# Rebuilding both ends of a decoder layer: weights, x, clearing, last scatters and the first expert's rows

**Trace summary.** How to read it: one execution, slowest core, us unless ns; L and a number is a source line. 1 busy time by engine, 2 the same in 40 slices (tenths; PEclk the granted TensorE clock), 3 DMA queues, 4 the chain that set the end, 5 groups by cost and what they waited for, 6 DMA issues and landing times. The chain is left out here.

```text
span 1075.0 us, 25548 instructions
## 1 busy us (share of the span) xinstructions
PE 930.8 (87%) x9797; PEld 776.6 (72%) x9797; DVE 707.0 (66%) x1878; ACT 484.2 (45%) x835; POOL 430.5 (40%) x598
## 2 busy tenths in 40 slices
PE   2379899998999899999998642999999999999996
PEld 2256777777777677777776421888888889898886
DVE  7247788887888778888887521656555555546553
ACT  2134555555555555656555211443434433334342
POOL 4011213233335334434433552427354454545372
PEclk8589999999999999999999755999999999999999
DMA  9723525444354444535444511316060605244232
GB/s 312 284 56 60 89 56 95 76 80 99 91 105 94 87 95 95 103 78 104 89 84 73 172 46 48 111 28 157 1 157 5 152 10 147 39 117 104 53 36 24
DMA packets 182067, 99.72 MB, mean 93 GB/s; under 512 B 137587, under 2 KB 176824, under 8 KB 180817
## 3 DMA queue, kind: packets, MB, share of 16 engines
q1 hardware_dynamic: 160464, 75.30, 29.7%
q0 software_dynamic: 12288, 14.69, 7.8%
q10 hardware_dynamic: 9216, 8.39, 2.4%
HBM read 37.41 MB, written 29.62 MB: 62 GB/s over the span
## 5 line engine op out<-in xcount | busy, mean ns | idle before, releaser
L1027 PE MATMUL o_bank<-w_hi,g_hi 128*128 128x256 f32 x512 | 150.6, 294 | 11.3 <-DVE g_lo L1135 11.3
L1055 ACT ACTIVATE act_out<-h_bank,b_now 128x512 f32<-128x512 f32 x128 | 87.3, 689 | 151.9 <-PE h_bank L1010 135.2
L1027 PE MATMUL o_bank<-w_hi,g_lo 128*128 128x256 f32 x512 | 146.3, 286 | 0.0
L1027 PE MATMUL o_bank<-w_lo,g_hi 128*128 128x256 f32 x512 | 146.2, 286 | 0.0
L1096 POOL TENSOR_TENSOR w_lo<-w_raw,w_hi 128x2048 fp32r<-128x2048 f32 x15 | 69.1, 4607 | 142.5 <-ACT w_hi L1068 79.5
L1133 DVE CAST g_hi<-act_out 128x512 fp32r<-128x512 f32 x128 | 87.2, 681 | 49.7 <-ACT act_out L1055 49.5
L1107 POOL DMA_INDIRECT out<-yw,token x64 | 104.7, 1636 | 16.3 <-issue 16.1
L1027 PEld LDWEIGHTS o_bank<-w_hi,g_hi 128*128 128x128 f32 x512 | 98.6, 193 | 16.3 <-DVE g_lo L1135 16.2
L1158 DVE TENSOR_TENSOR y<-o_bank,b_t 128x256 f32<-128x256 f32 x64 | 27.2, 425 | 118.2 <-PE o_bank L1027 118.0
L1010 PE MATMUL h_bank<-xT_hi,w_hi 128*128 128x512 f32 x256 | 101.9, 398 | 2.6 <-issue 2.6
L718 POOL TENSOR_TENSOR rot<-rope 128x512 f32<-128x512 f32 x32 | 40.7, 1272 | 152.7 <-DVE rope L587 152.7
(11 more groups left out here) (206 smaller groups left out, 2350.5 us busy)
## 6 DMA issues: line engine op xcount, KB each, us to landing
w_raw<-in_L_ffn_W SPq DMA_DIRECT2D x16, 1024.0 KB, 8.1
expert_rows<-r_xn SPq DMA_DIRECT2D x8, 1040.0 KB, 17.5
rows<-expert_rows SPq DMA_DIRECT2D x16, 520.0 KB, 4.3
ctx_now<-in_ctx ACTq DMA_DIRECT2D x32, 128.0 KB, 2.7
out<-x_all ACTq DMA_DIRECT2D x32, 128.0 KB, 1.7
x_all<-in_x SPq DMA_DIRECT2D x1, 3968.0 KB, 16.1
expert_rows<-r_xn,r_sidx POOLq DMA_INDIRECT x64, 2.5
b_t<-in_L_ffn_b SPq DMA_DIRECT2D x1, 1024.0 KB, 10.7
```

Source lines behind the costliest of these rows:

```text
L1027: mm = pe.matmul(o_bank[r % 2][:, 0:DIM], l[:, m, r * P:(r + 1) * P], w[:, m, :], start=k == 0, stop=k == 3 * MT - 1)
L1055: a.activation(act_out[m % 2][:], h_bank[m % 4][:], ACT.Gelu, bias=b1_now[:, m:m + 1]).then_inc(gelu_s, 1)
```

**Starting point.**

| what | value |
|---|---|
| time, median of 3 (lowest to highest) | 1078.07 us (1077.76 to 1081.34) |
| the profiled execution's own time | 1077.96 us |
| its span | 1075.0 us |
| PE, DVE, ACT, POOL busy | 87%, 66%, 45%, 40% of the span |
| mean granted TensorE clock | 0.941 |
| PE busy from 300 to 320 us | 18.77 of 20.00 us |
| PE busy from 0 to 30 us; 30 to 47 us | 6.64 us; 5.67 us |
| PE busy from 600 to 668 us | 24.11 us (11.99, 9.59 and 2.53 in its three parts) |

**Task.**

```python
def layernorm(x): return (x - mean(x)) / sqrt(var(x) + 1e-5)
def fake_quant_w(w):                       # per output row, int8 steps
    scale = maximum(max(abs(w), axis=1) / 127, EPS)
    return clip(round(w / scale), -127, 127) * scale
def self_attn(x):                          # x [32, 128, 256], 16 heads of 16
    q, k, v = (heads(x @ fake_quant_w(w).T + b) for w, b in qkv)
    return merge(softmax(q @ k.T * 0.25) @ v) @ fake_quant_w(wp).T + bp
def cross_attn(x, ctx):                    # plain weights, rope on q and k
    q, k, v = heads(rope(x @ Wq.T)), heads(rope(ctx @ Wk.T)), heads(ctx @ Wv.T)
    return merge(softmax(q @ k.T * 0.25) @ v) @ Wo.T
def moe(x):                                # 4096 tokens, 8 experts, top 2, 1024 slots each
    topv, topi = top_k(x @ Wr + br, 2); gates = softmax(topv)
    # token goes to slot (expert, rank among that expert's tokens), dropped from rank 1024 on
    xg = xpad[buf]; h = gelu(xg @ W1 + b1); out = h @ W2 + b2
    return zeros.at[buf].add(out * gate)
x = x + self_attn(layernorm(x))
x = x + cross_attn(layernorm(x), ctx)
x = x + moe(layernorm(x))
```

**Change tried.**

- Weights: only the two that project q and k are quantized and turned ahead of the first projection; the others follow at stages of the first turns. Cross weights arrive already turned from the host and are split by ScalarE and GpSimd. The quantizing uses one operation less per weight.
- Constants: GpSimd makes the identity first and the rest behind the first norm; VectorE clears the tiles.
- x comes in nine pieces. The first two go on SyncE's queue, the others and the clearing of the slots on ScalarE's, one clearing a turn.
- The first expert's weights are loaded in turn 26 of ScalarE's list; w1 is split by ScalarE and VectorE ahead of the last routing stages, the high part of w2 behind the turns. Their tiles take the place of x, whose image rows have been stored by then.
- Groups of 4, 2 and 1 images scatter two images a turn, before one.
- SyncE waits for all scatters in the attention block and loads the first expert's rows there.

```diff
+def scattered_in(i):
+    g = GROUP_OF[i]
+    k = i - GROUP_END[g] - 1 + GROUPS[g]
+    return GROUP_END[g] + (k if GROUPS[g] == GROUPS[0] else k // 2)
 def instances(stage, b):
     if stage in GROUPED:
         return [g for g, end in enumerate(GROUP_END) if end == b]
     if stage == "scatter":
-        return [i for i in range(BATCH) if GROUP_END[GROUP_OF[i]] + (i - GROUP_END[GROUP_OF[i]] - 1 + GROUPS[GROUP_OF[i]]) == b]
+        return [i for i in range(BATCH) if scattered_in(i) == b]
...
+        def load_weights(sp):
             s_w1, s_w2, s_b1, s_b2 = loaded
             sp.dma_start(w1_raw, W1[0].rearrange("(j c) n -> c j n", c=P)).then_inc(s_w1, 16)
             sp.dma_start(b1_rows[:], b1.rearrange("e (m p) -> (e m) p", p=P)).then_inc(s_b1, 16)
             sp.dma_start(w2_raw, W2[0].rearrange("(m c) n -> c m n", c=P)).then_inc(s_w2, 16)
             sp.dma_start(b2_t[:], b2.rearrange("(a e) d -> a e d", a=1).broadcast_to([P, EXPERTS, DIM])).then_inc(s_b2, 16)
...
+        def load_rows(sp):
+            for h in range(2):
+                start = h * (CAP // 2)
+                sp.dma_start(expert_rows[h][:], xg[start:start + CAP // 2, :].rearrange("(t p) d -> p t d", p=P)).then_inc(s_rows[h], 16)
+        def act_first(a, s_kept):
+            a.wait_ge(loaded[0], 16)
+            a.wait_ge(s_kept[0], 16 * 8)
+            a.activation(flat[0], w1_raw.rearrange("p j n -> p (j n)"), ACT.Copy).then_inc(split[0], 1)
+        def act_second(a, s_kept, s_b1T, b1_turned):
+            a.wait_ge(loaded[1], 16)
+            a.wait_ge(s_kept[2], 16 * 8)
+            a.activation(flat[2], w2_raw.rearrange("p m n -> p (m n)"), ACT.Copy).then_inc(split[2], 1)
+            a.wait_ge(s_b1T, 1)
+            a.activation(b1_t[:], b1_turned, ACT.Copy).then_inc(s_b1t, 1)
+        def dve_first(d, s_kept):
+            d.wait_ge(split[0], 1)
+            d.wait_ge(s_kept[1], 16 * 8)
+            d.tensor_tensor(flat[1], w1_raw.rearrange("p j n -> p (j n)"), flat[0].bitcast(F32), ALU.subtract).then_inc(split[1], 1)
+        def pe_first(pe, bank, s_b1T):
+            pe.wait_ge(loaded[2], 16)
+            n = EXPERTS * HIDDEN // P
+            pe.transpose(bank[:, 0:n], b1_rows[:], ident[0:n, 0:n]).then_inc(s_b1T, 1)
...
+        def load_x(sp, i):
+            lo, hi = X_CHUNKS[i]
+            if i > 1:
+                sp.wait_ge(s_x[i % 2], 16 * (i // 2))
+            sp.dma_start(x_all[:, lo:hi, :], x[lo:hi].rearrange("b s d -> s b d")).then_inc(s_x[i % 2], 16)
+        def zero_rows(sp, i):
+            if i == 0:
+                sp.wait_ge(s_zeros, 1)
+            sp.dma_start(xg[i * CAP:(i + 1) * CAP, :].rearrange("(p r) d -> p (r d)", p=P),
+                         empty[:].rearrange("p r d -> p (r d)")).then_inc(s_zero, 16)
         @block.sync
         def _(sp):
-            sp.dma_start(x_all[:, 0:1, :], x[0:1].rearrange("b s d -> s b d")).then_inc(s_first, 16)
+            load_x(sp, 0)
             for i, w in enumerate((*w_self, *w_cross)):
...
+                if i < 4:
+                    sp.dma_start(w_raw[i], w.rearrange("(j o) c -> o j c", o=P)).then_inc(s_w[i], 16)
+                elif i < 7:
+                    sp.dma_start(w_raw[i], w).then_inc(s_w[i], 16)
+                else:
+                    sp.dma_start(w_out["c"], w).then_inc(s_w[i], 16)
+            load_x(sp, 1)
             turns(sp, SP_ORDER, sp_layer, None)
-            sp.wait_ge(s_wT, 8)
-            load_first(sp)
-            sp.wait_ge(s_kept, 16 * BATCH)
+            for g, m in enumerate(GROUPS):
+                sp.wait_ge(s_scat[g], m * TOPK * 16)
+            load_rows(sp)
+            for k in s_kept:
+                sp.wait_ge(k, 16 * 8)
         @block.gpsimd
         def _(e):
             ch = Chain(e, pool_chain, pool_spare)
...
+            e.memset(ident[:], 0.0)
             e.memset(low_row[:], -1.0)
...
+            ch.link(e.memset(eps[:], LN_EPS))
             e.affine_select(out=low_row[:], in_=low_row[:], compare_op=ALU.not_equal, fill=0.0, base=0,
                             pattern=[[0, 1]], channel_multiplier=1)
...
+            e.affine_select(out=ident[:], in_=ident[:], compare_op=ALU.not_equal, fill=1.0, base=0,
+                            pattern=[[-1, P]], channel_multiplier=1).then_inc(s_ident, 1)
             e.memset(minus_half[:], -0.5)
             e.memset(minus_one[:], -1.0)
-            e.memset(R["total"][:, 0, :], 0.0)
             e.memset(one[:], 1.0)
-            e.memset(eps[:], LN_EPS)
-            e.memset(pool_spare[:], 0.0)
-            for s in "ac":
+            ch.link(e.memset(pool_spare[:], 0.0))
+            def constants():
+                e.memset(identb[:], 0.0)
+                e.memset(before[:], 1.0)
+                e.iota(first_token[:], pattern=[[SEQ, BATCH]], base=0, channel_multiplier=1)
+                e.iota(iota8_int[:], pattern=[[1, EXPERTS]], base=0, channel_multiplier=0)
+                ch.link(e.memset(sel_head[:], 0.0))
+                e.affine_select(out=identb[:], in_=identb[:], compare_op=ALU.not_equal, fill=1.0, base=0,
+                                pattern=[[-1, P]], channel_multiplier=1)
+                e.affine_select(out=before[:], in_=before[:], compare_op=ALU.is_gt, fill=0.0, base=0,
+                                pattern=[[1, P]], channel_multiplier=-1)
+                for off in (0, P // 2):
+                    ch.link(e.affine_select(out=sel_head[:], in_=sel_head[:], compare_op=ALU.not_equal, fill=1.0, base=-off,
+                                            pattern=[[-1, HALF], [0, P]], channel_multiplier=1))
+                e.tensor_copy(iota8[:], iota8_int[:])
+                e.tensor_copy(token_of[:], first_token[:])
+                e.memset(R["total"][:, 0, :], 0.0)
+                ch.link(e.iota(empty_token[:], pattern=[[1, CAP // P]], base=TOKENS, channel_multiplier=CAP // P))
+                e.memset(onesb[:], 1.0).then_inc(s_consts, 1)
+            def empty_tokens():
+                e.wait_ge(s_dve, 1)
+                e.tensor_copy(empty[:, :, TOKEN], empty_token[:]).then_inc(s_zeros, 1)
+            def cross_low():
+                for k in range(3):
+                    e.wait_ge(s_chi, k + 1)
+                    e.tensor_tensor(w_lo["c"][:, :, k, :], w_raw[4 + k], w_hi["c"][:, :, k, :].bitcast(F32),
+                                    ALU.subtract).then_inc(s_clo, 1)
+            turns(e, POOL_ORDER, pool_layer, pool_route, ch, {("a", "norm", 1): [constants], ("a", "norm", 3): [empty_tokens], ("c", "norm", 0): [cross_low]})
+            for g, m in enumerate(GROUPS):
+                e.wait_ge(s_scat[g], m * TOPK * 16)
+        @block.scalar
+        def _(e):
+            for i, w in enumerate(b_self):
+                e.dma_start(bias_raw[:, i, :], w.rearrange("(a d) -> a d", a=1).broadcast_to([2, DIM])).then_inc(s_bias, 16)
+            e.dma_start(cos_t, rope_cos).then_inc(s_const, 16)
+            e.dma_start(sin_t, rope_sin).then_inc(s_const, 16)
+            e.dma_start(wr_t[:], Wr.rearrange("(j c) e -> c j e", c=P)).then_inc(s_const, 16)
+            e.dma_start(br_t[:], br.rearrange("(a e) -> a e", a=1).broadcast_to([P, EXPERTS])).then_inc(s_const, 16)
+            def high(k):
+                e.wait_ge(s_wT, k + 1)
+                dst = w_out["a"] if k == 3 else w_hi["a"][:, :, k, :]
+                e.activation(dst, banks4["c"][:, k, :].rearrange("p (j o) -> p j o", j=KT), ACT.Copy).then_inc(s_whi, 1)
+            def cross_high():
+                for k in range(3):
+                    e.wait_ge(s_w[4 + k], 16)
+                    e.activation(w_hi["c"][:, :, k, :], w_raw[4 + k], ACT.Copy).then_inc(s_chi, 1)
+            ahead = {("a", "split_qk", 0): [lambda: high(0), lambda: high(1)], ("a", "split_v", 0): [lambda: high(2), cross_high],
+                     ("a", "take_o", 0): [lambda: high(3)], ("c", "split_qk", 22): [lambda: load_weights(e)],
+                     ("r", "turned", 30): [lambda: act_first(e, s_kept)]}
+            for i in range(2, len(X_CHUNKS)):
+                ahead["a", "split_qk", 4 * i - 7] = [lambda i=i: load_x(e, i)]
+            for i in range(EXPERTS):
+                ahead["a", "split_v", 2 + i] = [lambda i=i: zero_rows(e, i)]
+            turns(e, ACT_ORDER, act_layer, act_route, ahead=ahead)
+            act_second(e, s_kept, s_b1T, score["c"][0][:, 0:EXPERTS * HIDDEN // P])
+        @block.vector
+        def _(e):
+            ch = Chain(e, dve_chain, dve_spare)
+            def clear(s):
                 t = T[s]
                 e.memset(t["qk"][:, :, :, PARTS - 1, :], 0.0)
                 e.memset(t["nm"][:], 0.0)
...
+                e.memset(t["v"][:, :, :, HDIM:], 1.0)
+            def clear_rest():
+                clear("c")
+                ch.link(e.memset(empty[:], 0.0))
+                e.memset(dve_spare[:, 0:1], 0.0).then_inc(s_dve, 1)
+            e.memset(dve_spare[:], 0.0)
+            e.memset(bias2[:].bitcast(F32), 0.0)
```

(142 more changed lines are left out.)

89 lines of the change are left out of this document (16 added, 73 removed).

**After the run.** Change in run time: +1.5%.

| what | before | after |
|---|---|---|
| time, median | 1078.48 us (1077.76 to 1081.34) | 1095.67 us (1093.17 to 1097.81) |
| ratio to before | 1 | 1.0154, 95% interval 1.0119 to 1.0188 |
| span of the profiled execution (its own time) | 1075.0 us (1077.96) | 1096.1 us (1097.81) |
| mean granted TensorE clock | 0.941 | 0.933 |

The change made the kernel 17 us slower, where 28 us less were forecast.

The account below looks back on a forecast made before the run. The prediction took TensorE to bound the middle (87% of the span) and chains of latency the two ends: 1078 us less 16 us at the start and 12 us at the end gives 1050 us, range 1042 to 1061 us.

Parts of the forecast that it names:

- Work pushed into the ramp gives back about 3 us: Start of the kernel: clearing of tiles and empty rows, cross weights and clearing traffic beside the transfers cost about 3 us.
- The way to the other side: Middle turns: spread clearings and x chunks delay each transposed transfer 3 us, 60 us lost, about 1110 us; slower: chance 0.03.
- The start: From launch to the first score matmuls: earlier projection and transfer, less work pushed there, worth 16 us.
- the transfer: Start of the kernel: the transfer of transposed q and k finds a nearly free queue, another 5 us gained.
- the first projection: Start of the kernel: two quantized weights suffice, so it comes near 18 us instead of 31.75 us, 14 us earlier.
- The 4 us allowed for GpSimd's constants: Start of the kernel: quantizing a weight on VectorE allowed 4 us instead of some 3 us, as GpSimd still builds constants.
- The last scatters: End of the kernel: two images fewer in GpSimd's queue behind the last route save about 5 us.
- The low part of w1: End of the kernel: the first expert's weights split inside the tail mostly find slack; no size given.
- The start of the expert block: Block start to first hidden matmul: 8.2 us becomes 4.6 us with rows loaded during the block change, 3.6 us less.
- The first expert's split of w2: Expert block: the split that held a VectorE cast for 4.44 us leaves the path, some 3 us more gained.
- the end: Last scatters, start of the expert block and split of w2 together, worth 12 us.

**Why the prediction was wrong.**

The main cause: the clearing of the expert slots, spread by the change over eight turns, is issued by ScalarE 0.2 us behind the transfer that transposes stream a's q and k. In those turns that transfer lands after 7.8 us in the median instead of 4.4 us, TensorE waits for it 23.6 us in all against 2.2 us, and its clock falls after the waits. Nine turns, seven of them with a clearing, take 181.8 us instead of 153.4 us. With the clearings issued on the same queue in the same turns, but 6.4 us or more behind that transfer, when it has landed, the nine turns take 157.0 us, 3.6 us more than before, and the kernel takes 1068.96 us instead of 1095.67 us. The kernel before the change, with this part alone, takes 1104.20 us instead of 1079.82 us.

- **"Work pushed into the ramp gives back about 3 us" was the step that failed.** It was to cover the clearing of tiles, the cross weights and the traffic of the spread clearings. For the first turns it held: 2.8 us of the gain at the first scores were gone by stream a's fourth transfer. But it counted the clearings' traffic as harmless, since the queues carry little in the middle (79 GB/s, the DMA engines busy for 0.43 of these nine turns), and the seven turns with a clearing took 27.4 us more. A mean over a turn says nothing of the moment: the transposing transfers sit in its first part, and the clearing was put exactly there. The deciding number would have been TensorE's slack for that transfer, about 0.5 us in the kernel before (issued at 90.95 us, first used at 95.85 us, with a median landing of 4.4 us), against a clearing of 1 MB that lands after 5.4 us.
- **The way to the other side was named: clearings and pieces of x delay each transposed transfer by 3 us in both streams over ten turns, 60 us lost and 1110 us, with a chance of 0.03 for slower.** That the transfer on TensorE's path gets late was right. The size was not: 27.4 us over the seven turns with a clearing, 3.9 us a turn, and all of it at stream a. TensorE did not wait for stream c's transfer in those turns (2.1 us before the change). The pieces of x took little part: with them in place and the clearings moved 3.6 us remain. This way was wrongly discounted by the queues' mean load.
- **The start: 16 us forecast, 9.8 us measured** (stream a's fourth transfer at 81.13 instead of 90.95 us; 12.6 us at the first scores, less what the ramp gave back, 2.8 us). Of the 12.6 us the transfer, which no longer stands behind x and the clearing, gave 5.6 us, with 5 us forecast; the first projection gave 7.0 us, with 14 us forecast. It was put near 18 us and came at 24.75 us. The step took quantizing to start as soon as its weights had landed; but in VectorE's list the statistics of image 1 stand ahead of it, and their x was now issued behind eight weights, so that VectorE stood 10.32 us. With that piece of x issued first the projection came at 17.68 us. The 4 us allowed for GpSimd's constants beside the quantizing were not seen, because they were over when it began; with x early, two groups took 1.20 and 1.19 us instead of 0.62 and 0.43 us, 1.3 us in all.
- **The load of the first expert's weights in turn 26 had no term in the sum.** 3 MB beside the transposing transfers made one of stream c take 11.1 us and that turn 26.6 us instead of 16.4 us. With these loads issued by SyncE behind its last such transfer the turn took 17.5 us and the kernel 1086.89 us.
- **The last scatters: 5 us forecast, 3.2 us measured.** The low part of w1 was said to find slack. It did not: while VectorE ran it for 2.29 us, a one-column operation of GpSimd that otherwise takes 0.2 us took 2.18 us, and the scatters behind it started some 2 us later. With those 2 us back the gain would be 5.2 us, an estimate from the two numbers; no run took the split of w1 out.
- **The start of the expert block: 3.6 us forecast, 3.7 us measured.** From the block's start to the first hidden matmul 8.2 us became 4.5 us, with 4.6 us forecast.
- **The first expert's split of w2: 3 us forecast, 1.8 us measured.** The cast that took 4.44 us takes 0.43 us, and from the first hidden matmul to the end of the span 1.8 us less pass; that the rest had been slack was not tried.

The Trainium skill, in "DMA: Bandwidth & Descriptors", section "Issuing engines are not separate DMA queues", says that transfers started by different engines run on the same 16 DMA engines and interleave. The traces agree in that another queue did not keep the clearing out of the way: issued on ScalarE's queue 0.2 us behind a transfer on SyncE's queue, it delays that one from 4.4 to 7.8 us in the median, and its issue from 1.75 to 2.92 us to 3.60 to 3.76 us. The moment counts too: 1.8 to 3.0 us behind the start of stream c's transfer the same clearing left that one at 4.2 to 5.4 us in six turns of seven, against 4.3 to 5.6 us before.

The kernel that keeps the change but issues the clearings later in the turn, the expert's weights last and the second piece of x first takes 1051.25 us, 0.9751 of the time before (0.9717 to 0.9786). So gains of the forecast size exist (28.0 us against the 1079.21 us of the kernel before, with 28 us forecast), and these three placements took 42 to 44 us away from them. The parts differ from the sum, though: in that kernel's trace stream a's fourth transfer comes 17.6 us earlier than before (73.40 against 90.95 us), where 16 us were forecast for the start, so the rest gives about 10 us, where 12 us were forecast for the end. Alone, the loads at their new places measured 8.8 us (weights) and 6.5 us (x) less in the medians; with intervals that overlap that of the changed kernel, their sizes rest on the traces.

**What to carry to other kernels.**

A transfer moved out of a busy stage must be placed by its moment in the turn, not by the queue's mean load: find the transfer that the bound engine waits for next, and issue the large one well behind it. Here 0.2 us behind its start was costly, and behind its landing was not. On another issuing queue it is not out of the way. When loads are reordered, read the consumer's in-order list, since a small piece of data that an unimportant early operation needs can hold everything behind it.

**What the runs showed of the hardware that was not expected.**

- The moment at which a large transfer is issued counts. A 1040 KB write issued on another queue 0.2 us behind the start of a transposing transfer made that one land after 7.2 to 9.7 us; issued 1.8 to 3.0 us behind the start of such a transfer it left it at 4.2 to 5.4 us in six cases of seven and at 7.4 us in one.
- A wait costs TensorE more than its length. In the nine turns 18.9 us of idle time came with 10.1 us of slower matmuls: after 4 us in which it was busy for 0.41 us it ran at 1.2 GHz (granted clock 0.50), then went back to 2.4 GHz (1.00 from 180 us on). In seven windows of about a turn each, from 81 to 228 us, the mean clock was 0.85 to 0.92, against 1.00 in every such window of the kernel before.
- A GpSimd operation on one column took 2.18 us beside a VectorE operation of 2.29 us, as long as that ran; alone it takes 0.2 us.
